# Routing moved between the attention steps of the last half, and two expert tiles taken up before the last scaling

### Which function is being tuned?

```python
h = token_conv_and_layernorm(x)                      # 64 x 63 tokens of 256
h = h + causal_attention(layernorm(h))               # attention a, 16 heads
x = layernorm(h)
# dense path: attention b, then a gated unit of 1024 hidden features
hd = x + rmsnorm(attention_b(x) @ wo, attn_norm_w)
dense = hd + rmsnorm(silu(hd @ w1) * (hd @ w3) @ w2, ff_norm_w)
# sparse path: each token to the 2 best of 8 experts
probs = softmax(x @ router_w)
topw, topi = top_k(probs, 2)
moe = rmsnorm(sum_k topw[k] * expert[topi[k]](x), moe_norm_w)
out = h + dense + moe
```

### What was edited?

Only the last half and the first expert tiles differ. The ranking stands one step earlier on VectorE and is cut in two (`route_rank`, `route_share`). The first part of the counting of places stands in attention step 3 on TensorE, the rest ahead of turning the attention output, in bank 4 in place of 0. GpSimd sends the rows before it adds the first scaled sum to y (`join_first`). Tiles 0 and 1 of the experts are turned before the last `down`, copied before the last squares, and the last `scaled` stands in beat 1 of the tile pipeline on VectorE.

```diff
@@ GpSimd, half
-                if gb is not None:
-                    pool.wait_ge(s_y0, gb + 1)
-                    pool.wait_ge(s_rt, PRIME + gb * 2 + 1)
-                    pool.tensor_tensor(y[:], y[:], rt[:], ALU.add).then_inc(s_y1, 1)
+                if gb is not None and ga is not None:
+                    join_first(gb)
...
+                if gb is not None and ga is None:
+                    send(gb)
...
                 if ga is None:
+                    join_first(gb)
                     for e in range(E):
@@ ScalarE, half and beat
                 if A:
                     evac_n(1, ga)
+                else:
+                    attention_ended(act)
+                    evac_m(0, 0)
+                    evac_m(1, 1)
                 if Bh:
                     squares(gb, 1)
...
-                if real(b + 1):
...
+                if real(b + 1) and not (isinstance(b, int) and b < 1):
+                    evac_m(b + 1, 1 - r)
@@ TensorE, half and beat
                         if ahead < T:
                             score(1, gb, ahead)
+                        elif not A and j == T - 1:
+                            place_rows(gb, range(1))
                         turn_p(1, gb, j, 1)
                         weigh(1, gb, j, 0)
                         weigh(1, gb, j, 1)
...
+                if not A:
+                    place_rows(gb, range(1, T))
                 if Bh:
                     turn_o(1, gb)
-                if not A:
-
-                    pe.wait_ge(s_oT_a, gb * 4 + 4)
-                    place_rows(gb)
-                if Bh:
                     project_o(1, gb)
...
                     if A:
                         pe.wait_ge(s_k, ga * 4 + 2)
+                    else:
+                        pe.wait_ge(s_placed, G)
                     turn(hd, 4, s_hdT_ps)
...
                 if A:
                     turn_n(1, ga)
+                else:
+                    turn_m(0, 0, 0)
+                    turn_m(1, 1, 1)
                 if Bh:
                     down(gb, 7)
...
-                if real(b + 1):
+                if real(b + 1) and not (isinstance(b, int) and b < 1):
                     turn_m(b + 1, 1 - r, (four + 1) % 4)
@@ VectorE, half and beat
+                    if not A and j == 0:
+                        route_rank(gb)
+                    if not A and j == 1:
+                        route_share(gb)
                     if Bh:
                         after(1, gb, j)
-                    if not A and j == 1:
-                        route_top(gb)
...
                     hidden(gb, 7)
+                if A and Bh:
                     scaled(gb, 1, 6, W_FF)
...
+                if isinstance(b, int) and b == 1:
+                    scaled(G - 1, 1, 6, W_FF)
```

More of the change, by code:

```diff
@@ L272, in unit_bank, with place_bank @@
             return 0 if isinstance(g, int) and g == G - 1 and i % 2 else 4
+        def place_bank(g):
+            return 4 if isinstance(g, int) and g == G - 1 else 0
         def alone(a, g):
@@ L427, in send, with join_first @@
                             .then_inc(s_sent, 16)
+            def join_first(g):
+                pool.wait_ge(s_y0, g + 1)
+                pool.wait_ge(s_rt, PRIME + g * 2 + 1)
+                pool.tensor_tensor(y[:], y[:], rt[:], ALU.add).then_inc(s_y1, 1)
             def half(ga, gb):
@@ L633, in half, with evac_m @@
                     act.activation(lg[:], lg[:], ACT.Exp).then_inc(s_lge, 1)
+            def evac_m(t, r):
+                act.wait_ge(s_m_ps, t + 1)
+                if not isinstance(t, int) or t >= 2:
+                    act.wait_ge(s_mup_ps, t - 1)
+                act.activation(mT[:, r, :, :].rearrange("p c k -> p (c k)"), ps[:, 2 + r, 0:D], ACT.Copy).then_inc(s_mT, 1)
             pipeline(act, half)
-            attention_ended(act)
             def beat(b, four):
@@ L870, in route, with turn_m, place_rows @@
                 mm.then_inc(s_lg_ps, 1)
[L872 to L879, removed]
+            def turn_m(t, r, k):
+                pe.wait_ge(s_m[k], quarter(t, k))
+                if not isinstance(t, int) or t >= 2:
+                    pe.wait_ge(s_mT_low, t - 1)
+                for c in range(C):
+                    mm = pe.transpose(ps[:, 2 + r, P * c:P * c + P], m[:, k, P * c:P * c + P], ident[:])
+                mm.then_inc(s_m_ps, 1)
+            def place_rows(g, part=range(T)):
+                bank = place_bank(g)
+                if 0 in part:
+                    pe.wait_ge(s_chosen, g + 1)
+                    pe.wait_ge(s_w[3], 80)
+                    pe.matmul(ps[:, bank, 0:(T + 1) * E], before_t[:, 0, :], chosen[:].rearrange("p j e -> p (j e)"),
+                              start=True, stop=False, skip_group_check=True)
+                for j in part:
                     later = T - j
-                    mm = pe.matmul(ps[:, 0, (j + 1) * E:(T + 1) * E].rearrange("p (j e) -> p j e", e=E),
+                    mm = pe.matmul(ps[:, bank, (j + 1) * E:(T + 1) * E].rearrange("p (j e) -> p j e", e=E),
                                    before_t[:, 1, :], chosen[:, j:j + 1, :].broadcast_to([P, later, E]),
                                    start=False, stop=(j == T - 1), skip_group_check=True)
-                mm.then_inc(s_place, 1)
+                if T - 1 in part:
+                    mm.then_inc(s_place, 1)
             def half(ga, gb):
@@ L974, in _ @@
             pipeline(pe, half)
[L977 to L983, removed]
             def expert(t):
@@ L1226, in route_max, with route_rank @@
                    .then_inc(s_lgs, 1)
-            def route_top(g):
+            def route_rank(g):
                 dve.wait_ge(s_lge, g + 1)
@@ L1242, in route_top, with route_share @@
                 dve.tensor_scalar(chosen[:, 0:T, :], rank[:], 1.5, None, ALU.is_lt).then_inc(s_chosen, 1)
+            def route_share(g):
                 dve.scalar_tensor_tensor(out=pick[:, 2, :, :], in0=rank[:], scalar=0.5,
@@ L1254, in take_places @@
                 dve.wait_ge(s_place, g + 1)
-                counts = ps[:, 0, 0:(T + 1) * E].rearrange("p (j e) -> p j e", e=E)
+                counts = ps[:, place_bank(g), 0:(T + 1) * E].rearrange("p (j e) -> p j e", e=E)
                 link("b", g, dve.tensor_tensor(place[:], counts[:, 0:T, :],
                                                filled[:].unsqueeze(1).broadcast_to([P, T, E]), ALU.add))
-                dve.tensor_tensor(filled[:], filled[:], ps[:, 0, T * E:(T + 1) * E], ALU.add)\
+                dve.tensor_tensor(filled[:], filled[:], ps[:, place_bank(g), T * E:(T + 1) * E], ALU.add)\
                    .then_inc(s_placed, 1)
```

### What does the profiler show before the change?

One profiled execution on the slowest core, in us unless ns is written; L12 is line 12 of the kernel. 1 busy time (PEld: TensorE's weight loads), 2 busy tenths in 40 slices (PEclk: granted clock), 3 DMA queues, 4 the chain that ended last, 5 costly groups with the idle time before them and its releaser, 6 DMA issues.

```text
span 1328.9 us, 23301 instructions
## 1 busy us (share of the span) xinstructions
PE 1186.9 (89%) x7616; PEld 895.8 (67%) x7617; DVE 706.2 (53%) x1754; ACT 439.0 (33%) x931; POOL 386.9 (29%) x428
## 2 busy tenths in 40 slices
PE   3878999899989998998999899989977899999966
PEld 2546677677767776776677677767756677777742
DVE  3425744764475357445644754474445366666626
ACT  0413323332433233223323322433232244444423
POOL 1401413150314023221503150323115523333433
PEclk8869999899989998999999899989986999999988
DMA  7001000000000000000000000000033133333346
GB/s 279 1 0 33 9 25 16 32 32 0 16 32 32 0 30 18 32 16 32 20 12 16 32 32 0 16 0 32 0 143 100 52 106 104 108 106 109 115 158 236
DMA packets 38910, 70.82 MB, mean 53 GB/s; under 512 B 6174, under 2 KB 28513, under 8 KB 36961
## 3 DMA queue, kind: packets, MB, share of 16 engines
q1 hardware_dynamic: 27456, 46.19, 10.6%
q0 software_dynamic: 6672, 17.45, 3.5%
q10 hardware_dynamic: 4752, 6.82, 1.4%
HBM read 44.00 MB, written 27.48 MB: 54 GB/s over the span
## 4 chain that ended last, share of the span: by engine, by line
PE 73%; DVE 13%; ACT 7%; issue 4%; DMA 1%; POOL 1%; DVEq 0%; ACTq 0%; POOLq 0%; SPq 0%
PE ps L702 20%; PE ps L860 7%; PE ps L798 5%; PE ps L851 5%; PE ps L781 5%; PE ps L1021 5%; PE ps L813 4%; PE ps L852 4%; PE ps L853 4%; PE ps L1063 2%; PE ps L998 2%; PE ps L1000 2%; PE ps L999 2%; PE ps L772 2%; DVE scores L1133 2%
## 5 line engine op out<-in xcount | busy, mean ns | idle before, releaser
L1160 DVE SCALAR_TENSOR_TENSOR gate<-gate,ps 128x512 f32<-128x512 f32 x64 | 44.0, 687 | 182.3 <-ACT gate L566 182.3
L396 POOL TENSOR_TENSOR vare<-mv,epsv 128x4 f32<-128x4 f32 x24 | 4.8, 200 | 441.2 <-DVE mv L1112 441.2
L527 ACT ACTIVATE pT<-ps 128x512 f32<-128x512 f32 x128 | 76.4, 597 | 166.5 <-PE ps L798 166.5
L702 PE MATMUL ps<-nT,attnw 128*128 128x512 f32 x256 | 119.6, 617 | 7.0 <-ACT nT L532 7.0
L860 PE MATMUL ps<-w,hidT 128*128 128x256 f32 x512 | 124.0, 385 | 0.4 <-DVE hidT L1164 0.4
L1131 DVE TENSOR_REDUCE mx<-ps 128x16 f32<-128x1024 f32 x64 | 78.2, 1223 | 73.7 <-PE ps L781 73.7
L851 PE MATMUL ps<-hdT,w 128*128 128x512 f32 x256 | 109.8, 429 | 7.0 <-DVE hdT_low L1361 4.1
L415 POOL TENSOR_TENSOR kM<-kT,colv 128x512 f32<-128x512 f32 x64 | 65.9, 1041 | 156.9 <-DVE kT L1151 75.1
L798 PE MATMUL ps<-ident,probs 128*128 128x128 f32 x512 | 83.3, 286 | 30.3 <-ACT pT L527 12.4
L520 ACT ACTIVATE probs<-scores 128x1024 f32<-128x1024 f32 x64 | 67.7, 1057 | 119.9 <-DVE scores L1133 119.9
L860 PEld LDWEIGHTS ps<-w,hidT 128*128 128x128 f32 x512 | 94.2, 190 | 14.4 <-DVE hidT L1164 0.8
(11 more groups left out here) (154 smaller groups left out, 2306.6 us busy)
## 6 DMA issues: line engine op xcount, KB each, us to landing
m<-sent SPq DMA_DIRECT2D x72, 130.0 KB, 2.1
xT<-in_x SPq DMA_DIRECT2D x32, 256.0 KB, 4.0
zg<-back SPq DMA_DIRECT2D x8, 1024.0 KB, 6.4
wu_whole<-in_ew SPq DMA_DIRECT2D x1, 4096.0 KB, 12.7
my<-y_mid SPq DMA_DIRECT2D x32, 128.0 KB, 2.5
out<-my ACTq DMA_DIRECT2D x16, 252.0 KB
y_mid<-y SPq DMA_DIRECT2D x7, 512.0 KB, 2.9
attnw<-in_attn_w ACTq DMA_DIRECT2D x1, 2048.0 KB, 11.3
```

The lines of the kernel that those rows point to most:

```text
L527: act.activation(pT[:, c, :], ps[:, 2, :], ACT.Copy).then_inc(s_pT_a, 1)
L702: mm = pe.matmul(dst, left(c), right(c), start=(c == 0), stop=(c == chunks - 1))
```

### How fast was the old version?

| | |
|---|---|
| time, median of 3 runs | 1329.13 us (1328.52 to 1331.1) |
| time of the profiled execution | 1330.78 us |
| its span in the profile | 1328.9 us |
| PE busy | 1186.9 us, 89% |
| DVE busy | 706.2 us, 53% |
| ACT busy | 439.0 us, 33% |
| POOL busy | 386.9 us, 29% |
| mean granted clock of TensorE | 0.945 |
| chain that ended last | PE 73%, DVE 13%, ACT 7%, issue 4% |

### What happened to the run time?

Run time went down by 1.1%.

The changed kernel takes 1316.25 us (median of 4 runs, 1312.43 to 1316.68), the kernel before 1329.95 us in the runs beside it (1328.52 to 1331.1). The ratio is 0.9891 with a 95% interval of 0.9869 to 0.9913. The medians differ by 13.7 us; by the ratio it is 0.0109 of 1329.95, or 14.5 us. The profiled execution took 1316.58 us, with a span of 1314.7 us against 1328.9 us.

The account below looks back on a forecast made before the run. The chain through VectorE was taken to bound the last half. Routing's 5.7 to 9.2 us and the expert tiles' 5 to 6 us summed to 11 to 15, likeliest 12.5: 1316.6 us, range 1312 to 1321.5.

Parts of the forecast that it names:

- The pieces: Three savings on VectorE's chain in the last half: ranking, taking of places, and first expert tiles; 11 to 15 us in sum.
- a delay of 0.4 us: The moved ranking, 3.0 us, in VectorE's 2.59 us wait before the first `after`: claimed to end some 0.4 us late.
- Both routing pieces: Last half, earlier ranking and earlier taking of places: first scaling starts at 1003.0 or 999.5, worth 5.7 to 9.2 us.
- the low case: TensorE at the low clock before the first scaling: last `after` ends at 991.8, scaling starts at 1003.0, worth 5.7 us.
- the high case: Shorter idle keeps TensorE's clock high: last `after` ends at 990, first scaling starts at 999.5, worth 9.2 us.
- a block of 9.7 us: VectorE, from places taken at 999.01 through the tile list to the first scaling at 1008.68.
- two ways: To the first scaling: VectorE's places and tile list, 9.7 us; or turn, copy, projection, squares and root.
- the projection's way: Turn, copy, projection (6.29 us at low clock), squares and root (2.3 us): ends about 1003 at low clock, 997 at high.
- The way in which it could have become slower: Scaling inside the tile pipeline keeps TensorE's clock low, some 2.6 us a tile over six tiles: 1332 us, slower 0.03.
- the likeliest case: Whole change, all pieces summed: 12.5 us saved, within 11 to 15, giving 1316.6 us.
- what the tiles were to give: First expert tile follows the last down step at 1055.2, tile 2 at about 1060.3 for 1066.1: 5 to 6 us.

### Why was the prediction right, and which sizes were off?

The forecast was 1316.6 us, in a range of 1312 to 1321.5; the kernel took 1316.25, against 1329.95 before. The pieces and their waits were as forecast. The sizes of two terms were too small, and that the time came out so close is in part luck.

**Main cause.** The last half has no second group of tokens to fill its waits, and in two places VectorE did work that nothing needed yet, on the way of work that TensorE waited for. The first is the routing. Ranking stood before the row maxima of attention step 3, and counting and listing the places stood before the first scaling. Moving that alone brought the last down step 8.9 us forward and the kernel from 1330.88 to 1320.3 us, ratio 0.9929. The second is the last scaling, which waits for squares and a root and stood before the low part of the first expert tile. Moving only this, with the first two tiles turned and copied ahead of it, brought the kernel from 1330.88 to 1326.07 us, ratio 0.9963. Putting only this scaling back, with the tiles still turned early, restored 5.25 us of idle time on TensorE and took the kernel to 1322.87 us.

**The ranking was to bring step 3 forward by 3.1 us.** It brought 3.49 us. The part that was missed comes from a delay of 0.4 us that the forecast carried through to step 3. The ranking does push the division of step 0 and the maxima of step 2 back, by 0.23 us. But the division of step 1 waits for TensorE anyway, so the delay ends there. With the ranking alone put back, step 3 came 3.49 us later, TensorE again idled 4.17 us, and the kernel took 1321.21 us.

**Both routing pieces were to bring the first scaling forward by 5.7 us at the low clock and 9.2 us at the high one.** The profiled execution had 7.8 us, in between, because the clock held longer than the low case assumed. The last transposes of the attention weights still ran at the high clock (four in 0.66 us, 1.12 before). It fell early in the last value products, of which 32 took 1.87 us, for 1.42 us at the high clock and 1.93 us at the low one. The projection then took 5.98 us, against 6.29 before. With the last scaling put back, and with the sends put back, the clock stayed high to the end of the projection (3.72 us for it), and the first scaling came 9.7 and 9.9 us earlier than before. That is beyond the high case by 0.5 and 0.7 us; 0.4 of it is the delay of step 3 that did not come. The high case was also 0.2 us off in its own sum: 990 and a block of 9.7 us make 999.7, not 999.5. These rows are the granted clock of the changed kernel from the last transposes of step 3, in four stretches (length, then busy time and instructions of TensorE, its weight loads, VectorE, ScalarE and GpSimd, then clock, DMA share and GB/s):

```profile
983.30:989.50 6.20, 5.21 (x61) 4.75 (x58) 1.41 (x5) 2.07 (x3) 0.00 (x0) 0.74 0.00 0
989.50:1000.20 10.70, 7.69 (x24) 5.89 (x23) 9.17 (x26) 2.88 (x10) 1.29 (x3) 0.66 0.02 5
1000.20:1010.00 9.80, 5.45 (x16) 4.37 (x17) 4.23 (x7) 1.20 (x2) 7.50 (x9) 0.50 0.59 200
1010.00:1020.00 10.00, 10.00 (x46) 8.24 (x45) 3.48 (x6) 4.49 (x6) 7.56 (x4) 0.99 0.78 277
```

And the same stretches of the kernel with only the sends put back:

```profile
982.40:988.60 6.20, 5.05 (x68) 4.18 (x64) 2.38 (x12) 2.48 (x4) 0.00 (x0) 1.00 0.01 3
988.60:997.20 8.60, 3.72 (x16) 2.96 (x16) 8.15 (x20) 2.36 (x10) 1.33 (x2) 0.91 0.00 0
997.20:1006.00 8.80, 4.45 (x14) 3.56 (x15) 4.23 (x8) 1.20 (x2) 6.26 (x5) 0.50 0.39 131
1006.00:1016.00 10.00, 10.00 (x39) 8.06 (x38) 2.75 (x4) 3.09 (x4) 8.45 (x8) 0.84 0.44 137
```

**Which of two ways sets the first scaling was said to depend on the clock, and does.** At the falling clock the projection's way ends last: the scaling waits 0.97 us for the root. At the high clock it has no wait, and the tile list, 9.7 us of VectorE, sets it. With the counting of places put back behind the turning of the attention output, the list set it again, it came 3.6 us later, and the kernel took 1321.72 us.

**A term that the sum left out:** the gated unit, from its first product to the last down step, took 36.88 us instead of 37.97. The clock came back sooner after its start. Products started 0.43 us apart for 3.6 us of it, for 5.7 us before. In the two traces with the high clock ahead of it, this stretch took 37.73 and 37.85 us. So of the 2.1 us that these traces were ahead of the changed kernel at the first scaling, 1.1 us were left at the last down step. This is no rule of the clock: the kernel before and the one with only the tiles and the last scaling moved also had the projection at the lower clock (6.29 and 6.31 us), and their gated units took 37.97 and 38.02 us. Why the clock came back sooner in the changed kernel was not settled.

**The first expert tile was to follow 2.2 us behind the start of the last down step, and tile 2 after 7.3 us.** They came after 2.37 and 7.47 us, where it was 7.25 and 13.11. The gain of 5.6 us lies in the 5 to 6 us that were forecast. The 0.17 us on both go with a stall of VectorE that the forecast had not seen (described in the last section).

**Rows sent earlier were said to free nothing.** With the old order of the sends the kernel took 1316.46 us, and the last send was issued 29 us before the first row was turned.

**The way in which it could have become slower,** a tile pipeline that stutters at the low clock because of the scaling inside it, did not occur: TensorE waits once, 1.40 us for tile 2, and the granted clock of the 35 us from the first product on is 1.00, where it was 0.92.

**The gain was to last through the expert tiles.** It did in the main: of the 14.5 us that the profiled pair had gained at tile 2, counted from the first maxima of the last half, 13.5 were left at the end. Some 0.3 us of the loss lie in the first tiles, in all five kernels with the late scaling; the rest is within the spread of this stretch.

**What added up to the near hit.** The forecast took off 12.5 us, and the medians differ by 13.7. In the profiled pair the stretches that the change touches gained 8.9 + 5.6 = 14.5 us. Two terms were too small. The first scaling came 7.8 us earlier, for some 7.0 in the likeliest case (12.5 less 5.5, the middle of what the tiles were to give). Of these 0.8 us, 0.4 are the delay of step 3 that did not come; the rest goes with the clock and was not measured apart. And the gated unit gave 1.1 us that were not in the sum. The median came out only 0.35 us from the forecast because the kernel before took 0.8 us more in the runs beside the changed one (1329.95 us) than in those that the forecast started from (1329.13 us), and because the stretch behind tile 2 took 1.0 us more. That these stood against the missed terms is luck.

### What carries over to other kernels?

In a last pass that has no neighbour to overlap with, look at each engine for instructions whose result is wanted late and which stand before one that another engine waits for: order alone was worth 1.1% here, with no instruction saved. A wait for a long chain (squares, root, scaling) should stand behind the first work of the next stage, when buffers allow it. Ask of each part of such a change whether its wait was on the chain: the early sends moved nothing, and the early turning moved 0.1 us as long as the scaling stood before the first product.

### What did the runs show of the hardware that was not expected?

A VectorE copy of 4 elements per partition takes 0.16 us, but 2.04 us in the changed kernel at 1043.26, and 1.45 us at 1051.43. Both end with the GpSimd instruction that was under way, the splitting of expert weights in the first case and the sum of y in the second: 1042.92 + 2.35 = 1045.27 and 1050.47 + 2.37 = 1052.84, against 1045.30 and 1052.88 for the copies. The same is seen before the change (2.21 us at 1060.03, beside a sum of 2.35 us from 1059.85), and with only the routing moved (2.22 us). In between, VectorE products with one input in the accumulators (`mup`, 0.41 us at 1050.65) ran beside the same GpSimd sum at their usual length. By the Trainium skill, "SBUF — State Buffer", section "Who interferes with whom", VectorE and GpSimd share a pair of ports that a copy in a two-port mode takes as a whole, so that whichever of the two engines issues second waits for the first. The trace agrees in that each of the four copies above was issued second and ends within 0.05 us of the GpSimd instruction; that these copies run in a two-port mode is not shown by a row.

It goes the other way too. GpSimd's sum of y takes 2.42 us when it comes behind the sends, and 3.33 us when it is issued 0.1 us behind VectorE's sum `hd` of 1.22 us, as before the change and with the sends put back. The same section of the Trainium skill says that a VectorE instruction with two inputs in SBUF contends with a GpSimd instruction that reads SBUF; the trace agrees, with 3.33 for 2.42 us: 0.9 us more, beside 1.1 us for which `hd` was still running.

The stall on the first copy lies on the way to TensorE: the rows of the first tile were copied by about 1043.7, but their low part started only at 1045.22, and TensorE took up the product at 1045.77, 0.38 us after the last down step's end.

TensorE's clock fell at different moments in kernels with the same instructions up to there: the changed kernel and the one with only the routing moved had places taken at 24.19 us, the variants with the scaling or the sends put back at 23.11 and 23.12 us, counted from the first maxima of the last half. What decides it was not settled. These two variants were run on another chip than the other four, each with the kernel before beside it, so the chip is one candidate and the single execution another.
